# Cross attention rewritten: scores in four row groups, row sums from a column of ones in the values, and a new order of work

## The chip, the cores and the metric

The kernel runs on one core of one Trainium2 chip. The metric is device microseconds of one execution. TensorE (PE) multiplies, VectorE (DVE), ScalarE (ACT) and GpSimd (POOL) work on the results, and SyncE (SP) issues most transfers. PEld is TensorE's loading of weights, the operand that stays in the array while the other streams past.

## The reference, cut to what matters

The program is a perceiver block of two layers on 32 batch elements of 64 tokens with 256 features. The part in question is the cross attention of its second layer, on a context of 256 positions whose keys K and values V were projected earlier:

```python
# xn: layer norm of x; heads H = 16, head size 16
q = xn @ Wq.T + bq                     # (32, 64, 256)
scores = q_h @ K_h.T / sqrt(16)        # (32, 16, 64, 256)
scores += attn_mask                    # (64, 256), and -1e30 where the context is padding
p = softmax(scores, axis=-1)
x = x + (p @ V_h) @ Wo.T + bo
```

All data are float32.

## The kernel before, in words

Every stage is a function with a block of its own, and an all-engine barrier stands between two stages. `stage_delta_net` (L305) has, beside its own work, the projection of keys and values for all 16 token tiles (a tile is two batch elements) and writes them to DRAM: `kT_scr` with 128 features by 256 positions twice, and `v_scr` with 128 positions by 256 features twice. `stage_cross_attention` (L1563) reads them back.

In `stage_cross_attention` one batch element is one pass: `i` is the tile, `p` which of its two elements. First all queries are projected (L1640) and scaled (L1783). Then, for each pass:

- GpSimd copies the queries into `qm`, once per head with the other heads' features set to zero (L1747), since one matmul contracts over all 128 features.
- TensorE multiplies them with the keys, eight matmuls of 128 x 256 (`scores`, L1652). A matmul is two records in the trace.
- VectorE adds the mask and finds the row maxima (`logits`, L1805), one instruction per pair of heads, and negates the maxima (`negate`, L1813).
- ScalarE takes the exponentials and sums the rows (L1721).
- VectorE inverts the sums (L1795), and GpSimd multiplies the probabilities, 128 x 2048 of them, with the inverses (L1755).
- TensorE transposes them in four jobs of four (`transposes`, L1663; one record each) into PSUM banks 4 and 5. ScalarE copies the jobs of bank 4 (L1730), VectorE those of bank 5 (L1821).
- TensorE multiplies the transposed probabilities with the values: 16 matmuls at four column positions of the array, 32 columns of values as weights and 128 columns streaming (`values`, L1677).
- VectorE picks each head's half out and adds the bias (L1830, L1834).

Once a tile TensorE projects the output (L1685, L1686) and VectorE adds it to `x` (L1839). The order on each engine is the order of the code. TensorE's is `apply` (L1688): the scores of two passes on, the four transposes, the projection of the tile before, the values. The middle tiles run in hardware loops (`Fori`). Keys, padding rows and values are double buffered; SyncE loads keys and padding when `slot_free` tells that the scores of a pass were read, and values when the product before was made.

## Time and profile before

| what | us |
|---|---|
| median of three runs (2176.30 to 2184.57) | 2176.31 |
| profiled execution | 2180.41 |
| its span | 2178.6 |
| cross attention, from its first load (1157.24) to the end of its last addition | 334 |
| of it before the first transposes (1208.23) | 51 |
| one pass of the 32 | 8.9 |

The time of the profiled execution has 1.8 us outside its span. A timeline merges instructions of one line that follow each other, with their count; its times are from the start of the span. A group counts all instructions of one line. "128*32" is the part of the array used, rows by columns; "128x256 f32" is what streams. PEclk, the granted clock, is a share of 2.4 GHz.

### The profile page before, as it was taken

Reading aid. Unit: us, or ns where it says so; the run is one execution under the profiler, and the core shown is the slowest. Engines: PE = TensorE matmul, PEld = TensorE weight load, DVE = VectorE, ACT = ScalarE, POOL = GpSimd, SP = SyncE. Lnnn points to the kernel's source line nnn. Section 1 sums busy time; section 2 is a strip of 40 time slices with the busy share of each in tenths; the row PEclk is TensorE's granted clock in tenths of the full one; section 3 lists DMA queues with packets and bytes.
Section 4 is the critical chain, followed back from the end, with each engine's and each line's share of the span. In section 5 each row is a group of like instructions: output and inputs, shape, how many; then the busy total and the mean of one; then the engine's idle time right before and its main releaser. Section 6 shows DMA issues by size and latency. Waiting matters only on the chain. (4 is left out here: it accounts for less than half of the span.)

```text
span 2178.6 us, 35098 instructions
## 1 busy us (share of the span) xinstructions
PE 1572.8 (72%) x12895; PEld 1083.9 (50%) x12899; DVE 1105.0 (51%) x2407; ACT 644.6 (30%) x1286; POOL 473.5 (22%) x474
## 2 busy tenths in 40 slices
PE   5669989897483346999936788884789998587008
PEld 3336748575272234565522666662666766333003
DVE  5458495775613570000023677774354557544981
ACT  2243424333010001211101555562222222223531
POOL 0117062340300001323311666661000000000500
PEclk9868696886665557999977999997899999789559
DMA  9312032131110004423220122222201001000001
GB/s 326 95 29 98 31 84 74 40 117 40 40 59 25 17 0 136 116 75 99 67 49 28 58 61 61 61 64 77 72 20 39 19 19 40 1 0 0 0 0 39
DMA packets 125897, 124.00 MB, mean 57 GB/s; under 512 B 46427, under 2 KB 107108, under 8 KB 124773
## 3 DMA queue, kind: packets, MB, share of 16 engines
q1 hardware_dynamic: 99236, 90.09, 13.9%
q10 hardware_dynamic: 20416, 24.12, 3.2%
q0 software_dynamic: 6144, 8.39, 2.1%
q8 instruction: 70, 1.15, 0.2%
q14 instruction: 31, 0.25, 0.0%
HBM read 82.73 MB, written 31.46 MB: 52 GB/s over the span
## 5 line engine op out<-in xcount | busy, mean ns | idle before, releaser
L2357 POOL TENSOR_SCALAR ff_u<-ff_u 128x2048 f32<-128x2048 f32 x6 | 34.5, 5749 | 556.3 <-ACT ff_u L2330 556.3
L1652 PE MATMUL ca_ps<-ca_kT,ca_qm 128*128 128x256 f32 x512 | 127.1, 404 | 25.7 <-DVE ca_nmx L1813 21.4
L1721 ACT ACTIVATE ca_prob<-ca_lg,ca_nmx 128x256 f32<-128x256 f32 x256 | 126.9, 496 | 59.6 <-DVE ca_nmx L1813 57.4
L1755 POOL TENSOR_TENSOR ca_prob<-ca_prob,ca_rinv 128x1024 f32<-128x1024 f32 x64 | 119.8, 1893 | 102.3 <-DVE ca_rinv L1795 102.3
L1652 PEld LDWEIGHTS ca_ps<-ca_kT,ca_qm 128*128 128x128 f32 x512 | 100.3, 201 | 49.1 <-DVE ca_nmx L1813 21.4
L1465 PE MATMUL ex_ps_y<-ex_w,ex_hT 128*128 128x256 f32 x512 | 120.0, 388 | 0.9 <-ACT ex_hT L1491 0.9
L1454 PE MATMUL ex_ps_h<-ex_xiT,ex_w 128*128 128x512 f32 x256 | 113.8, 603 | 8.1 <-DMA ex_b<-in_L_ffn_b_dram 8.1
L1805 DVE CUSTOM_DVE_ANT_0 ca_lg<-ca_ps,ca_amb 128x256 f32<-128x256 f32 x256 | 93.0, 420 | 36.7 <-ACT ca_prob L1721 20.2
L1465 PEld LDWEIGHTS ex_ps_y<-ex_w,ex_hT 128*128 128x128 f32 x512 | 95.9, 192 | 21.8 <-issue 9.6
L1432 POOL DMA_INDIRECT moe_out_scr<-ex_yg,moe_idx_tab x32 | 50.4, 1575 | 209.5 <-DVE ex_yg L1512 202.2
L2294 PE MATMUL ff_ps<-main_xnT,main_ffn_wT 128*128 x192 | 84.4, 602 | 6.1 <-DVE main_xnT L2394 6.1
L1418 POOL DMA_INDIRECT ex_xi<-moe_xn_scr,moe_idx_tab x32 | 31.2, 974 | 260.8 <-issue 260.8
L1491 ACT ACTIVATE ex_hT<-ex_ps_h,ex_b 128x512 f32<-128x512 f32 x64 | 44.0, 687 | 145.4 <-PE ex_ps_h L1454 145.4
L1747 POOL TENSOR_TENSOR ca_qm<-ca_q,main_consts 128x512 f32<-128x512 f32 x64 | 70.5, 1122 | 70.9 <-DVE ca_q L1783 67.5
L1512 DVE TENSOR_SCALAR ex_yg<-ex_ps_y,moe_gate_tab 128x256 f32<-128x256 f32 x32 | 13.3, 477 | 141.7 <-PE ex_ps_y L1466 141.7
L1961 PE MATMUL sa_ps<-sa_xu,sa_wq 128*128 128x256 f32 x256 | 63.5, 405 | 29.8 <-DVE sa_xu L2092 15.1
L2284 PE MATMUL ff_ps<-main_consts,ff_col 128*1 128x128 f32 x5 | 1.8, 352 | 115.1 <-DVE ff_col L2370 115.1
L1454 PEld LDWEIGHTS ex_ps_h<-ex_xiT,ex_w 128*128 128x128 f32 x256 | 48.6, 193 | 69.3 <-issue 69.3
L642 PE MATMUL dn_ps<-dn_wv,dn_ctxT 128*128 128x256 f32 x256 | 61.1, 394 | 27.9 <-DVE main_x L1031 27.9
L1663 PE MATMUL ca_ps<-main_consts,ca_prob 128*128 128x128 f32 x512 | 71.7, 279 | 9.8 <-ACT ca_pT L1730 7.7
L1502 DVE COPY ex_xiT<-ex_ps_x 128x1024 f32<-128x1024 f32 x8 | 9.8, 1224 | 130.6 <-PE ex_ps_x L1444 130.6
L1539 PE MATMUL fm_ps<-main_consts,fm_xn 128*128 128x128 f32 x96 | 29.6, 440 | 60.4 <-DVE fm_xn L1549 59.6
(341 smaller groups left out, 3602.3 us busy)
## 6 DMA issues: line engine op xcount, KB each, us to landing
ex_w<-in_L_ffn_W_dram SPq DMA_DIRECT2D x16, 1024.0 KB
xa_ctxT<-in_ctxT_dram SPq DMA_DIRECT2D x32, 256.0 KB, 4.6
xa_ctxN<-in_ctx_dram SPq DMA_DIRECT2D x16, 512.0 KB, 6.1
kT_scr<-dn_kT ACTq DMA_DIRECT2D x16, 512.0 KB, 4.1
v_scr<-dn_v ACTq DMA_DIRECT2D x16, 512.0 KB, 4.9
ca_kT<-kT_scr SPq DMA_DIRECT2D x32, 256.0 KB, 2.7
ca_v<-v_scr SPq DMA_DIRECT2D x32, 256.0 KB, 2.6
sa_vs<-sa_v SPq DMA_DIRECT2D x16, 512.0 KB, 5.3
```

The costliest lines, as they stand in the source:

```text
L642: mm = nc.tensor.matmul(ps[:, 6 + b, k * D:(k + 1) * D], ctxT[:, i % 2, c, b, k * P:(k + 1) * P], wv[:, c, :], start=(c == 0), stop=(c == ...
L1432: pool.indirect_dma_start(out_scr, bass.IndirectOffsetOnAxis(ap=idx_tab[:, e, c:c + 1], axis=0), yg[:, e % 2, c, :], None, compute_op=ALU. ...
L1454: mm = nc.tensor.matmul(ps_h[:, k % 4, :], w1[:, p, f, k * P:(k + 1) * P], xiT[:, p, f, :], start=(f == 0), stop=(f == DC - 1))
L1465: nc.tensor.matmul(out, hT[:, k, c * P:(c + 1) * P], w2[:, p, k, :], start=(k == 0), stop=False)
L1652: mm = nc.tensor.matmul(ps[:, 2 * f + r // 2, (r % 2) * S2:(r % 2 + 1) * S2], qm[:, p, f, 2 * r:2 * r + 2], kT[:, p, f, :], start=True, st ...
L1663: mm = nc.tensor.transpose(ps[:, 4 + k % 2, (j * 2 + c) * P:(j * 2 + c + 1) * P], prob[:, p, 2 * k + j, c * P:(c + 1) * P], ident)
L1721: ins = nc.scalar.activation(prob[:, p, r], lg[:, p, r], ACT.Exp, bias=nmx[:, p, r:r + 1], accum_out=sums[:, p, r:r + 1])
L1747: ins = nc.gpsimd.tensor_tensor(qm[:, p, f], q[:, f, bass.ds(i * P + p * S, S)].unsqueeze(1).to_broadcast([P, 8, S]), consts[:, C_HEADSUM, ...
L1755: nc.gpsimd.tensor_tensor(half, half, rinv[:, p, f * 4:f * 4 + 4].unsqueeze(2).to_broadcast([P, 4, S2]), ALU.mult).then_inc(m["prob_ready" ...
L1805: ins = nc.vector.tensor_tensor_reduce(lg[:, p, f * 4 + r], ps[:, 2 * f + r // 2, (r % 2) * S2:(r % 2 + 1) * S2], amb[:, p], 1.0, -3e38, A ...
L1961: mm = nc.tensor.matmul(bank[:, 0:UT], w[:, c, f * P:(f + 1) * P], xu[:, p, c, :], start=(c == 0), stop=(c == DC - 1))
L2294: mm = nc.tensor.matmul(ps[:, n % 4, :], wT[:, c, n * P:(n + 1) * P], xnT[:, c, bass.ds(g * GT, GT)], start=(c == 0), stop=(c == DC - 1))
```

## The change

The stage is written anew, without loops in hardware.

- Scores: `qm` has two copies per pair of heads instead of eight, and each matmul contracts over the 32 features of one pair: four row positions of the array, `qm[32 * r:32 * r + 32]`, into four banks.
- The queries of a tile are projected two tiles ahead, within the passes, by four matmuls of 128 columns, and leave PSUM by ScalarE, negated and scaled; VectorE then looks for minima, and the exponential has scale -1, so that nothing is negated.
- The values have 17 columns a head, the last of them ones. The product has the transposed probabilities as weights (64 columns, one head) and the 17 columns streaming: 32 matmuls a pass. Its last column is the row sum. One reciprocal and one multiplication of 128 x 256 a tile normalise (`normalise`), after which the result is transposed (`turned`) and projected.
- The ones are written by VectorE at the start of `stage_delta_net`; ScalarE's copy of the values there leaves them alone, and `v_scr` grows from 256 to 272 columns.
- The padding rows of all passes come by one load; GpSimd forms masks from them (`rows`) and adds the output bias to `x`.
- PSUM banks 4 and 5 serve in turn five jobs a pass: four transposes and a projection or the like. Every logit and every exponential has its own semaphore step.
- SyncE loads values before the next keys, each after its own wait.

```diff
@@ stage_delta_net
-        v = s.sb("v", [P, 2, 2, D])
+        v = s.sb("v", [P, 2, 2, H * 17])
...
-                    ins = nc.scalar.copy(v[:, b], ps[:, 6 + b, :])
+                    ins = nc.scalar.copy(v[:, b].rearrange("p k (h x) -> p (k h) x", x=17)[:, :, 0:16],
+                                         ps[:, 6 + b, :].rearrange("p (h x) -> p h x", x=16))
...
+            nc.vector.memset(v[:].rearrange("p b k x -> p (b k x)"), 1.0).then_inc(m["set_ready"], 1)
@@ stage_cross_attention
+        def bank(n, job):
+            return 4 + (n * 5 + job) % 2
+        def weighted(t):
+            return ps[:, 6 + t % 2, 0:H * (HD + 1)].rearrange("p (h x) -> p h x", h=H)
+        # sync
+            sp.dma_start(pm[:], a["pad"].rearrange("i b s -> (i b) s").partition_broadcast(P)).then_inc(m["pm_in"], 16)
+            for n in range(NP):
+                t, p = divmod(n, 2)
+                if t:
+                    sp.wait_ge(m["s_made"], n - 1)
+                sp.dma_start(kT[:, p], kT_scr[t, p]).then_inc(kT_in[p], 16)
...
+                if t:
+                    sp.wait_ge(m["pv_made"], n - 1)
+                sp.dma_start(v[:, p], v_scr[t, p]).then_inc(v_in[p], 16)
+        # tensor
+            def scores(n):
+                pe.wait_ge(m["qm_ready"], n + 1)
+                pe.wait_ge(kT_in[n % 2], n // 2 * 16 + 16)
+                if n:
+                    pe.wait_ge(m["lg_ready"], n * PAIRS)
                 for f in range(DC):
                     for r in range(4):
-                        mm = nc.tensor.matmul(ps[:, 2 * f + r // 2, (r % 2) * S2:(r % 2 + 1) * S2], qm[:, p, f, 2 * r:2 * r + 2],
-                                              kT[:, p, f, :], start=True, stop=True)
+                        mm = nc.tensor.matmul(ps[:, r, f * S2:(f + 1) * S2], qm[32 * r:32 * r + 32, n % 2, f], kT[32 * r:32 * r + 32, n % 2, f, :],
+                                              start=True, stop=True)
...
+            def values(n):
+                t, p = divmod(n, 2)
+                pe.wait_ge(v_in[p], t * 16 + 16)
+                if t >= 2:
+                    pe.wait_ge(m["o_ready"], t - 1)
+                pe.wait_ge(m["pT_keptA"], n * 2 + 2)
+                pe.wait_ge(m["pT_keptD"], n * 2 + 2)
+                for h in range(H):
+                    for c in range(2):
+                        mm = nc.tensor.matmul(weighted(t)[p * S:(p + 1) * S, h], pT[:, h // 2, c, h % 2 * S:(h % 2 + 1) * S],
+                                              v[:, p, c, h * (HD + 1):(h + 1) * (HD + 1)], start=(c == 0), stop=(c == 1))
...
-                        for r in range(4):
-                            mm = nc.tensor.matmul(ps[32 * r:32 * r + 32, 6, f * P:(f + 1) * P], v[:, p, c, f * P + 32 * r:f * P + 32 * r + 32],
-                                                  pT[:, f * 4 + r, c], start=(c == 0), stop=(c == 1), tile_position=(0, 32 * r))
+            for n in range(NP):
+                t, p = divmod(n, 2)
+                for k in range(4):
+                    transposes(n, k)
+                if n + 2 < NP:
+                    scores(n + 2)
+                if p == 0 and t >= 2:
+                    free_bank(n, 4)
+                    project(t - 2, bank(n, 4))
+                if p == 1 and (t >= 1 or t + 2 < NT):
+                    free_bank(n, 4)
+                    if t >= 1:
+                        turned(t - 1, bank(n, 4))
+                    if t + 2 < NT:
+                        queries(t + 2, bank(n, 4))
+                values(n)
+        # scalar
+                    nc.scalar.activation(prob[:, n % 2, j], lg[:, n % 2, j], ACT.Exp, bias=mn[:, n % 2, j:j + 1],
+                                         scale=-1.0).then_inc(m["exp_ready"], 1)
+            def turned(t, b):
...
+                    ins = nc.scalar.activation(oT[:, f], ps[:, b, f * P:(f + 1) * P], ACT.Identity, bias=bv[:, f:f + 1])
+        # gpsimd
-                    nc.gpsimd.tensor_tensor(half, half, rinv[:, p, f * 4:f * 4 + 4].unsqueeze(2).to_broadcast([P, 4, S2]),
-                                            ALU.mult).then_inc(m["prob_ready"], 1)
+            def rows(n):
...
+                nc.gpsimd.tensor_scalar(pad[:], pm[:, n], 1e30, None, ALU.mult).then_inc(m["pad_ready"], 1)
+                pool.wait_ge(m["pad_ready"], n + 1)
+                nc.gpsimd.tensor_tensor(amb[:, n % 2], pad[:], am[:], ALU.subtract).then_inc(m["amb_ready"], 1)
...
+            for n in range(2):
+                rows(n)
+            for n in range(NP):
+                masks(n)
+        # vector
+            def normalise(t):
+                dve.wait_ge(m["pv_made"], t * 2 + 2)
+                nc.vector.reciprocal(rinv[:], weighted(t)[:, :, HD]).then_inc(m["rinv_ready"], 1)
...
+                nc.vector.tensor_tensor(o[:], weighted(t)[:, :, 0:HD], rinv[:].unsqueeze(2).to_broadcast([P, H, HD]),
+                                        ALU.mult).then_inc(m["o_ready"], 1)
+            for n in range(NP):
...
+                if more:
+                    logits(n + 1, 0, 2)
+                if p == 1 and t >= 2:
+                    update(t - 2, bank(n - 1, 4))
+                if more:
+                    logits(n + 1, 2, 4)
+                keep(n, 1)
+                if more:
+                    logits(n + 1, 4, 8)
+                keep(n, 3)
+                if p == 0 and t:
+                    normalise(t - 1)
```

TensorE before, the body of its loop: the two passes of a tile. L1652 are scores, L1663 transposes, L1685 and L1686 the projection, L1677 the values (32 columns of weights, 128 streaming).

```order
 L1652 MATMUL ca_ps<-ca_kT,ca_qm 128x256 x8
 L1694 ISA
 L1660 ISA
 L1663 MATMUL ca_ps<-main_consts,ca_prob 128x128 x8
 L1694 REGISTER_ALU
 L1660 REGISTER_ALU
 L1663 MATMUL ca_ps<-main_consts,ca_prob 128x128 x8
 L1682 ISA
 L1685 MATMUL ca_ps<-ca_wo,ca_oT 128x256 x2
 L1686 MATMUL ca_ps<-ca_bo,main_consts 128x256
```

TensorE after, two passes of the middle. L1670 are transposes, L1645 scores, L1690 the transposed output, L1634 the queries of a later tile, L1696 the projection, L1683 the values.

```order
 L1670 MATMUL ca_ps<-main_consts,ca_prob 128x128 x16
 L1645 MATMUL ca_ps<-ca_kT,ca_qm 128x256 x8
 L1690 MATMUL ca_ps<-main_consts,ca_o 128x128 x2
 L1634 MATMUL ca_ps<-main_xnT,ca_wq 128x128 x4
 L1683 MATMUL ca_ps<-ca_v,ca_pT 64x17 x32
 L1670 MATMUL ca_ps<-main_consts,ca_prob 128x128 x16
 L1645 MATMUL ca_ps<-ca_kT,ca_qm 128x256 x8
 L1696 MATMUL ca_ps<-ca_wo,ca_oT 128x256 x2
```

The scores now follow the transposes, the side jobs stand between scores and values, and the values are twice as many matmuls of a much smaller shape.

SyncE before, in its loop: the load of keys and padding rows of one pass, then the values of another.

```order
 L1614 DMA ca_kT<-kT_scr 128x512
 L1615 ISA
 L1615 DMA ca_pm<-in_pad_dram 128x256
 L1618 REGISTER_ALU
 L1620 REGISTER_ALU
 L1620 DMA ca_v<-v_scr 128x512
```

SyncE after, from the head of the stage to the first loads that wait.

```order
 L1613 DMA ca_pm<-in_pad_dram 128x8192
 L1618 DMA ca_kT<-kT_scr 128x512
 L1625 DMA ca_v<-v_scr 128x544
 L1618 DMA ca_kT<-kT_scr 128x512
 L1620 DMA ca_wo<-in_L_xattn_WoT_dram 128x2x256
```

The padding rows went to the head. Keys and values alternate, and the keys of a pass stand behind the values of the pass before, whose load waits for the product two passes before that one.

## Rows read from the trace of the kernel before

**Rows 1.** The page's first line, and its granted clock in 40 slices.

```profile
span 2178.6 us, 35098 instructions
...
PEclk9868696886665557999977999997899999789559
```

**Rows 2.** Stretch: us; busy of PE, PEld, DVE, ACT, POOL; clock; DMA, GB/s.

```profile
1190.00:1493.00 303.00, 251.20 (x2144) 198.33 (x2144) 208.33 (x817) 170.97 (x577) 186.29 (x126) 0.97 0.19 56
```

**Rows 3.** Timeline, one pass; start us, us, engine, line, what, [idle before <-releaser].

```profile
1306.32 3.72 PE L1652 MATMUL ca_ps<-ca_kT,ca_qm 128*128 128x256 f32 x16 [0.35 <-DVE ca_nmx L1813]
1309.88 1.04 PE L1663 MATMUL ca_ps<-main_consts,ca_prob 128*128 128x128 f32 x8
1311.15 1.20 PE L1663 MATMUL ca_ps<-main_consts,ca_prob 128*128 128x128 f32 x8 [0.24 <-ACT ca_pT L1730]
1313.43 1.08 PE L1677 MATMUL ca_ps<-ca_pT,ca_v 128*32 128x128 f32 x32 [1.07 <-DVE ca_pT L1821]
1315.20 0.48 PE L1652 MATMUL ca_ps<-ca_kT,ca_qm 128*128 128x256 f32 x1 [0.69 <-DVE ca_nmx L1813]
...
1312.39 0.69 DVE L1821 COPY ca_pT<-ca_ps 128x512 f32<-128x512 f32 x1 [0.75 <-PE ca_ps L1663]
1313.00 0.41 DVE L1805 CUSTOM_DVE_ANT_0 ca_lg<-ca_ps,ca_amb 128x256 f32<-128x256 f32 x1
1314.61 0.54 DVE L1813 TENSOR_SCALAR ca_nmx<-ca_mx 128x4 f32<-128x4 f32 x1 [0.16 <-DVE ca_mx L1805]
...
1311.85 0.58 ACT L1730 COPY ca_pT<-ca_ps 128x512 f32<-128x512 f32 x1 [0.75 <-PE ca_ps L1663]
```

**Rows 4.** PE timeline: first matmuls, first and last transposes, last product.

```profile
1162.64 3.78 PE L1640 MATMUL ca_ps<-main_xnT,ca_wq 128*128 x4 [6.64 <-DMA ca_am<-in_fside_SxS_dram]
...
1208.23 1.04 PE L1663 MATMUL ca_ps<-main_consts,ca_prob 128*128 128x128 f32 x8
...
1483.74 1.09 PE L1663 MATMUL ca_ps<-main_consts,ca_prob 128*128 128x128 f32 x8
1490.17 0.69 PE L1686 MATMUL ca_ps<-ca_bo,main_consts 1*128 1x256 f32 x2
```

**Rows 5.** Groups of cross attention; count, busy us, mean ns, idle before.

```profile
L1721 ACT ACTIVATE ca_prob<-ca_lg,ca_nmx 128x256 f32<-128x256 f32 x256 | 126.9, 496 | 59.6 <-DVE ca_nmx L1813 57.4 <-PE ca_ps L1663 0.2
L1839 DVE TENSOR_TENSOR main_x<-ca_ps,main_x 128x256 f32 x13 | 5.4, 412 | 0.0
```

**Rows 6.** SyncE timeline at the head; DMA part of the page.

```profile
1157.24 0.38 SPq L1607 DMA_DIRECT2D ca_wq<-in_L_xattn_WqT_dram  x1
1159.50 1.20 SPq L1609 DMA_DIRECT2D ca_am<-in_fside_SxS_dram  x2
...
ca_kT<-kT_scr SPq DMA_DIRECT2D x32, 256.0 KB, 2.7
```

**Rows 7.** DMA issues with sizes and us to landing.

```profile
main_x<-in_x_dram SPq DMA_DIRECT2D x4, 512.0 KB, 7.5
ex_moe<-moe_out_scr SPq DMA_DIRECT2D x1, 2048.0 KB, 8.2
```

**Rows 8.** A GpSimd group of near shape in another stage.

```profile
L396 POOL TENSOR_TENSOR dn_prod<-dn_Lg,dn_Ti 128x240 f32<-128x240 f32 x6 | 3.8, 634 | 0.5
```

**Rows 9.** PE timeline of narrow matmuls in other stages.

```profile
395.79 2.27 PE L577 MATMUL dn_ps<-dn_qkm,dn_sq 32*64 32x256 f32 x64 [1.03 <-DVE dn_var L1012]
...
481.09 3.63 PE L514 MATMUL dn_ps<-main_consts,dn_sq 128*128 128x8 f32 x32
...
239.87 7.01 PE L620 MATMUL dn_ps<-dn_xn,dn_qkd 64*64 64x16 f32 x128
```

**Rows 10.** Busy time by stretch, where narrow matmuls stand and after them.

```profile
353.00:357.00 4.00, 4.00 (x31) 3.80 (x30) 0.00 (x0) 1.07 (x2) 0.00 (x0) 1.00 0.29 77
360.00:387.00 27.00, 26.78 (x427) 22.57 (x425) 6.92 (x12) 12.38 (x20) 2.50 (x2) 0.50 0.03 9
90.00:660.00 570.00, 460.08 (x5663) 326.70 (x5666) 353.11 (x580) 193.10 (x284) 168.23 (x272) 0.76 0.20 58
```

More of the change, by code:

```diff
@@ new lines, in _ @@
+            queries(0, 4)
+            queries(1, 5)
+            scores(0)
+            scores(1)
+            pe.wait_ge(m["wo_in"], 48)
+            for n in range(NP):
+                t, p = divmod(n, 2)
+                for k in range(4):
+                    transposes(n, k)
[11 more added lines that the diff above has]
+                values(n)
@@ L1725, in copies @@
-            def copies(i, p):
-                n = i * 2 + p
-                act.wait_ge(m["pv_made"], n + 2)
-                for k in range(2):
-                    act.wait_ge(m["pT_made"], n * 2 + k + 1)
-                    nc.scalar.copy(pT[:, 4 * k:4 * k + 2], ps[:, 4, :]).then_inc(m["evacA"], 1)
-            for p in range(2):
-                exponentials(0, p)
-            with act.Fori(0, NT - 1) as i:
-                for p in range(2):
-                    copies(i, p)
-                    act.wait_ge(m["pT_madeD"], i * 4 + 2 * p + 2)
-                    exponentials(i + 1, p)
@@ L1739, in _, with queries @@
-            for p in range(2):
-                copies(NT - 1, p)
+            act.wait_ge(m["nbq_ready"], 1)
+            def queries(t, b):
+                act.wait_ge(m["q_made"], t + 1)
+                if t >= 2:
+                    act.wait_ge(m["qm_ready"], t * 2 - 2)
+                for f in range(DC):
+                    ins = nc.scalar.activation(q[:, t % 2, f], ps[:, b, D + f * P:D + (f + 1) * P], ACT.Identity, bias=nbq[:, f:f + 1], scale=-SCALE)
+                ins.then_inc(m["q_ready"], 1)
@@ new lines, in exponentials, with keep @@
+            def exponentials(n, j0, j1):
+                if n >= 2:
+                    act.wait_ge(m["pT_madeD"], n * 2 - 2)
+                for j in range(j0, j1):
+                    act.wait_ge(m["lg_ready"], n * PAIRS + j + 1)
+                    nc.scalar.activation(prob[:, n % 2, j], lg[:, n % 2, j], ACT.Exp, bias=mn[:, n % 2, j:j + 1],
+                                         scale=-1.0).then_inc(m["exp_ready"], 1)
+            def keep(n, k):
+                if n:
+                    act.wait_ge(m["pv_made"], n)
+                act.wait_ge(m["pT_madeA"], n * 2 + k // 2 + 1)
+                nc.scalar.copy(pT[:, 2 * k:2 * k + 2], ps[:, bank(n, k), :]).then_inc(m["pT_keptA"], 1)
@@ new lines, in turned @@
+            def turned(t, b):
+                act.wait_ge(m["oT_made"], t + 1)
+                act.wait_ge(m["q_made"], min(t + 4, NT))
+                if t:
+                    act.wait_ge(m["wo_made"], t)
+                for f in range(DC):
+                    ins = nc.scalar.activation(oT[:, f], ps[:, b, f * P:(f + 1) * P], ACT.Identity, bias=bv[:, f:f + 1])
+                ins.then_inc(m["oT_ready"], 1)
+            queries(0, 4)
+            queries(1, 5)
+            exponentials(0, 0, PAIRS)
@@ new lines, in _ @@
+            act.wait_ge(m["wo_in"], 48)
+            for n in range(NP):
+                t, p = divmod(n, 2)
+                more = n + 1 < NP
+                if more:
+                    exponentials(n + 1, 0, 2)
+                if p == 0:
+                    if t >= 2:
+                        turned(t - 2, bank(n - 1, 4))
+                    if 1 <= t and t + 1 < NT:
+                        queries(t + 1, bank(n - 1, 4))
+                if more:
+                    exponentials(n + 1, 2, 4)
+                keep(n, 0)
+                if more:
+                    exponentials(n + 1, 4, 6)
+                keep(n, 2)
+                if more:
+                    exponentials(n + 1, 6, 8)
@@ L1884, in _, with logits @@
-            update(NT - 1)
+            dve.wait_ge(m["w_in"], 64)
+            nc.vector.tensor_scalar(nbq[:], bq[:], -SCALE, None, ALU.mult).then_inc(m["nbq_ready"], 1)
+            def logits(n, j0, j1):
+                if j0 == 0:
+                    dve.wait_ge(m["amb_ready"], n + 1)
+                    if n >= 2:
+                        dve.wait_ge(m["exp_ready"], (n - 1) * PAIRS)
+                    dve.wait_ge(m["s_made"], n + 1)
+                for j in range(j0, j1):
+                    nc.vector.tensor_tensor_reduce(lg[:, n % 2, j], ps[:, j % 4, j // 4 * S2:(j // 4 + 1) * S2], amb[:, n % 2],
+                                                   1.0, 3e38, ALU.add, ALU.min, mn[:, n % 2, j:j + 1]).then_inc(m["lg_ready"], 1)
```

330 lines of the change are left out of this document (111 added, 219 removed).

## The prediction, made before the changed kernel was run

> **What bounds the kernel now.** I began with the page's slices of the granted clock and the span [rows 1], then took the time by stretch [rows 2], the timeline of one pass [rows 3], and the two ends of the stage [rows 4]. A pass is the work of one batch element (two per token tile, 32 in all); the stretch in question holds nothing but cross attention, so the chain that ended last, which lies wholly in the feed forward at the end of the program, says nothing of it. The stages meet at barriers, and what this one gains or loses the whole program gains or loses.
>
> In 1190 to 1493 us TensorE is busy 251.2 of 303 us at a mean clock of 0.97 [rows 2]. In one pass the scores start at 1306.32 and the next ones at 1315.20: 8.88 us [rows 3]. The same comes from the ends: 31 passes between the first transposes at 1208.23 and the last pass's at 1483.74, 8.89 each [rows 4]. The reader is to see the ring in rows 3: scores 3.72 us, eight transposes, a copy by ScalarE, the other eight, VectorE's copy at 1312.39, then its four logits from 1313.00, the negated maxima at 1314.61 (0.54), and only then the next scores. The values product (1.08) stands beside the logits. So TensorE and one VectorE stretch of about 3 us take turns, and 3.72 of the 8.88 us are scores. The span is 2178.6 us [rows 1], the profiled execution 2180.4, the median of the runs 2176.3, so 4.1 less than the execution against which I sum.
>
> **The head.** Before, seven loads are issued from 1157.24 to 1160.7 [rows 6]; all queries are projected, and the first transposes come at 1208.23 [rows 4]. After, TensorE needs four loads, issued by about 1159.4, and starts near 1161.2 (before, its first matmul is at 1162.64, 1.9 us past the last issue's end at 1160.7). Then the padding rows of all passes (1 MB instead of 32 KB each) must land, since POOL forms the masks before the first masked queries. 512 KB took 7.5 us and 2048 KB 8.2 [rows 7], a small load 2.7 [rows 6]; from 1160 I take 6, so 1166. POOL's four row operations at 0.63 [rows 8] and two of half that size and less, 0.4 each (an estimate), give 1169.4. Scores (at the low clock, 1.7 with their drain about 2.1), eight logits at 0.344 (four of them fill the time from 1313.00 to 1314.45, where the 0.16 idle before 1314.61 begins [rows 3]; less 0.08 for the last reading), 2.8, and the second scores give the first transposes at about 1176.5. That is 31.7 us earlier. The bounds of the load, 2.7 and 8.2, move this by 3 us down and 2 up.
>
> **One pass at the upper clock.** I count from the end of a values product. Eight transposes need 0.87 (1.04 with the drain [rows 3]); ScalarE's copy 0.58, VectorE's 0.69, then the other eight: done at 2.4. Two things end later. VectorE's last four logits, behind its first copy, are done at 1.75 + 4 x 0.344 = 3.1. And SyncE issues the values load first, then the keys load (the new order of its queue): 0.1 + 0.43, then 2.7 to landing [rows 6], so 3.3 to 3.6 where the two loads run together. Scores start at 3.4. They are eight matmuls on 32 of 128 rows each, at four row positions. The nearest row is L577, which also uses row quarters: 64 records of 256 columns in 2.27 us [rows 9], where 16 such records on full rows take 3.72 [rows 3], so these would take 14.9 one by one. It has also two column halves; taking a factor of four alone, 3.46 / 4 = 0.86, and with the hand-over 1.0. Between come, in turn, an output projection (four records at 0.216, 0.86) and a transposed output with the queries of a later tile (two at 0.11, eight at 0.112), 1.0 on average.
>
> The values product is 32 matmuls, 64 records, each with 64 columns of weights and only 17 to stream, all into one half of the columns, so that nothing runs beside anything. Rows bound it from both sides: L1677, weights of 32 columns, 32 records in 1.08 [rows 3], 34 ns each, would give 2.2 us; L514, weights of 128 columns and 8 to stream, 32 records in 3.63 [rows 9], 113 ns each, gives 7.2. The latter row shows that the weights set the pace. Half the columns is 57 to 58 ns, and I take 3.7 us, 2.7 more than now. Scores save 2.7. Sum of a pass: 3.4 + 1.0 + 1.0 + 3.7, with 0.13 for hand-overs 9.23.
>
> ScalarE stays inside: eight exponentials at no more than 0.50 [rows 5], two copies of 0.58, and four small ones in two passes, 5.8 at most. VectorE: 2.8 of logits, 1.4 of copies, about 0.5 of normalising and adding, 4.7. POOL loses two multiplications of 1024 columns a pass. None is near 9.2, and the gains there are hidden by TensorE. 31 x (9.23 - 8.88) = +10.9.
>
> **The tail.** Now 7.5 us from the last transposes to the end [rows 4, 5]; after, the pass itself (4.0 to the values, 3.8 for them), then reciprocal, product, transposes, bias, projection and addition in a chain of about 3.3: 11.1, +3.6. The strided copy of values in the earlier stage and 6% more bytes in its store have the same instruction counts; I take nothing, beside its DMA waits. At the upper clock in all: -31.7 + 10.9 + 3.6 = -17.2, and 2180.4 - 17.2 = 2163.2.
>
> **The clock.** It is the term that decides. In 353 to 357 the clock is 1.00; then narrow matmuls follow, TensorE is busy 26.78 of 27 us from 360 to 387, and the clock is at 0.50, which is 1.2 of the 2.4 GHz [rows 10]. So a busy engine isn't enough: what it does is narrow, 16 columns on a part of the array. The present stage is nearly all wide work and stands at 0.97 [rows 2]. After the change 3.7 of each 9.2 us are matmuls of 17 columns into half the array, and the scores use a quarter of the rows at a time. Where the two kinds alternate, in 90 to 660, the mean is 0.76 [rows 10]. I take 0.78: the low level for 44% of a pass of 10.3, 4.5 us. Some 80% of that is TensorE's own work, of which half is lost, 1.8; the waits for copies and for the keys, 1.8 a pass, swallow about 0.7. That leaves 1.1 a pass, 31 x 1.1 = +34.
>
> Here a rule weighs against this. The Trainium skill, "TensorE: Matmul & The Clock Gate", section "Why this matters for your kernels", says that matmuls kept going without long gaps keep the clock up. By it this term would be nothing, since no gap of the new pass is longer than now; the time of that is the first rival's. The row of 360 to 387 doesn't bear it out.
>
> **The sum.** -17.2 + 34 = +17: 2197.4 for the profiled execution, 2193 against the median.
>
> **The rivals.** First, faster: the clock holds at the upper level, since transposes, projections and scores in every pass are wide. For it: 0.97 now, with gaps in each pass. Against: rows 10. Time 2163.2, or 2159. It decides as long as the clock costs under 17.2 / 31 = 0.55 us a pass. Second, the clock stays low once it has fallen, as it did over 27 us there. At 1.2 GHz L620, 64 columns of weights, two at a time, takes 7.01 for 128 records [rows 9], so one at a time 110 ns, 7.0 for the values; with 4.0 for the transposes' part (the 2.4 above with 1.7 of matmuls twice as long, less what the copies hide), 1.7 of scores and 1.9 of the rest, the doubles of 0.86 and 1.0, 14.6 a pass, +5.4 x 31 = +166: 2329, or 2325. Against it: wide work in each pass brought the clock back in 90 to 660. Third, the row quarters don't run side by side: scores stay at 3.5, +2.6 x 31 = +81 on the upper clock, 2240 by the median, more with the clock; the L577 row speaks against.
>
> The Trainium skill, same page, section "Part 3: Packing small matmuls", gives 3.07 for four row groups, where I take four. By it the scores would take 0.27 us more a pass, some 8 us in all, an estimate from that page.
>
> **How the numbers follow.** 0.57 for the forecast (2178 to 2225 by the median as its own range, for clock costs of 0.6 to 2 us a pass), 0.25 for the first rival, 0.08 for the second, 0.06 for the third, 0.04 for others. The bounds of the values product (2.2 and 7.2 us) would move the time by -46 and +108; near 3.7 lies the row that it scales from, so I keep 10% of it, 12 us each way. The range is 2154 to 2250: it takes in the first rival and most of the third. A difference within 0.5%, 11 us, is about what can't be told from none. The first rival lies mostly beyond -0.5%: faster 0.24. The low end of the forecast and the high end of that rival give same 0.18, the rest is slower, 0.58.
>
> **What the profile would show.** Scores in about 1.0 us for 16 records; the values line's 64 records a pass in 3.7 at a clock of 1 and 7 at 0.5; the stage's granted clock near 0.78; the first transposes near 1176; scores that wait for the keys' DMA. The prediction is wrong if the clock is above 0.9 in the stage, or at 0.5 throughout, or if the values records come closer together than 50 ns.

## The result and the profile after

The changed kernel takes 2209.0 us (median of four runs, 2197.9 to 2220.6) against 2177.7 before: ratio 1.0138, 95% interval 1.0081 to 1.0195. It is slower by 31 us, where 17 were forecast (2193, range 2154 to 2250). The profiled execution takes 2210.7 us, its span 2208.9; that of before is 30.3 shorter [rows 1].

First the page of the changed kernel, the parts that answer to rows 1, and the group of the values product:

```profile
span 2208.9 us, 35952 instructions
...
PEclk9868795986765558999967888885799999689559
...
L1683 PE MATMUL ca_ps<-ca_v,ca_pT 128*64 128x17 f32 x2048 | 137.5, 218 | 0.5 <-DVE ca_pT L1843 0.5
```

The clock of slices 23 to 27 was 9 in each before and is 8 now. The values product is the group to look at: 2048 matmul records with almost no idle time before them (0.5 us). A mean of 218 ns says how long one record is underway, not how fast they follow each other. For that the timeline is read; start us, us, engine, line, what, [idle before <-releaser]. Head, one pass and end of the stage:

```profile
1160.83 0.38 SPq L1609 DMA_DIRECT2D ca_wq<-in_L_xattn_WqT_dram  x1
1163.02 0.59 SPq L1613 DMA_DIRECT2D ca_pm<-in_pad_dram  x1
1168.26 0.87 POOL L1804 TENSOR_SCALAR ca_pad<-ca_pm 128x256 f32<-128x256 uint8 x1 [44.86 <-DMA ca_pm<-in_pad_dram]
1172.46 2.09 PE L1645 MATMUL ca_ps<-ca_kT,ca_qm 32*128 32x256 f32 x16 [4.07 <-POOL ca_qm L1796]
...
1179.76 1.97 PE L1670 MATMUL ca_ps<-main_consts,ca_prob 128*128 128x128 f32 x8
...
1337.39 1.10 PE L1670 MATMUL ca_ps<-main_consts,ca_prob 128*128 128x128 f32 x8
1337.86 0.43 SPq L1618 DMA_DIRECT2D ca_kT<-kT_scr  x1
1338.79 1.22 PE L1670 MATMUL ca_ps<-main_consts,ca_prob 128*128 128x128 f32 x8 [0.29 <-ACT ca_pT L1750]
1340.24 0.42 DVE L1836 CUSTOM_DVE_ANT_0 ca_lg<-ca_ps,ca_amb 128x256 f32<-128x256 f32 x1
1340.92 1.15 PE L1645 MATMUL ca_ps<-ca_kT,ca_qm 32*128 32x256 f32 x16 [0.92 <-DMA ca_kT<-kT_scr]
1342.00 0.44 PE L1690 MATMUL ca_ps<-main_consts,ca_o 128*128 128x128 f32 x2
1342.27 1.06 PE L1634 MATMUL ca_ps<-main_xnT,ca_wq 128*128 128x128 f32 x8
1343.26 3.91 PE L1683 MATMUL ca_ps<-ca_v,ca_pT 128*64 128x17 f32 x64
1347.09 1.09 PE L1670 MATMUL ca_ps<-main_consts,ca_prob 128*128 128x128 f32 x8
...
1504.71 3.94 PE L1670 MATMUL ca_ps<-main_consts,ca_prob 128*128 128x128 f32 x16
...
1509.59 6.98 PE L1683 MATMUL ca_ps<-ca_v,ca_pT 128*64 128x17 f32 x64 [0.49 <-DVE ca_pT L1843]
1516.49 2.08 PE L1696 MATMUL ca_ps<-ca_wo,ca_oT 128*128 128x256 f32 x4
1518.68 0.42 DVE L1857 TENSOR_TENSOR main_x<-ca_ps,main_x 128x256 f32<-128x256 f32 x1 [9.24 <-PE ca_ps L1696]
1519.02 0.25 DVE L1847 RECIPROCAL ca_rinv<-ca_ps 128x16 f32<-128x16 f32 x1
...
1523.50 0.42 DVE L1857 TENSOR_TENSOR main_x<-ca_ps,main_x 128x256 f32<-128x256 f32 x1 [3.70 <-PE ca_ps L1696]
```

Between 1337.39 and 1347.09 the clock is at its upper level, and the reader sees where a pass of 9.70 us goes: 3.53 to the start of the scores (transposes, copies, and at the end 0.92 of waiting for the keys, issued at 1337.86 behind the values load), 1.08 for the scores, 1.26 for the transposed output and the queries, 3.83 for the values. In rows 3 it was 3.72 of scores and a values product of 1.08. In the last product the same 64 records take 6.98 us. Behind it comes first the projection of the tile before (1516.49), then VectorE's addition of that (1518.68), and only then the last reciprocal (1519.02): from the end of the product to the end of the stage it is 7.4 us.

The clock by stretch: us; busy of PE, PEld, DVE, ACT, POOL; clock; DMA, GB/s. First most of the stage, then two neighbouring stretches in its middle, then its end:

```profile
1180.00:1490.00 310.00, 283.81 (x3063) 241.91 (x3062) 139.23 (x589) 151.62 (x360) 77.27 (x131) 0.86 0.17 52
1332.20:1356.00 23.80, 21.35 (x273) 18.27 (x266) 11.16 (x48) 11.90 (x28) 6.12 (x11) 1.00 0.15 47
1356.10:1362.90 6.80, 6.45 (x43) 5.17 (x41) 2.67 (x10) 2.77 (x6) 0.00 (x0) 0.50 0.26 82
1489.00:1524.00 35.00, 31.12 (x200) 25.99 (x198) 6.50 (x19) 5.28 (x13) 0.00 (x0) 0.50 0.03 9
```

Before, the mean was 0.97 [rows 2]. Now the clock goes up and down between its two levels, and at the end of the stage it stays at 1.2 GHz for the last passes, while TensorE is busy 31.12 of 35 us. TensorE is busy 0.90 of the stretch at 1.00 and 0.95 of that at 0.50. This alone doesn't say what brought the clock down, since a slower TensorE has less to wait for (0.35 us ahead of the scores at 1361.30, instead of 0.92).

The sum of the result: from the first load to the first transposes the stage takes 18.9 us instead of 51.0 [rows 4, 6], -32.1. The 31 passes go from 8.89 to (1504.71 - 1179.76) / 31 = 10.48, +49.4. From the last transposes to the end of the last addition it is 19.2 instead of 7.6, +11.6. That makes +29.0. The stages ahead of this one ended 3.6 us later, those behind it took 2.3 less, in all 30.3.

### The profile page after: what moved, and what is told of

Its sections match the earlier page's. It is cut to its first block and busy times, and to the rows that moved or that the text cites. A ratio compares the mean times of both kernels' runs of the same rounds, so it can differ in the third digit from the quotient of the medians.

```text
span 2208.9 us, 35952 instructions
## 1 busy us (share of the span) xinstructions
PE 1626.8 (74%) x14019; PEld 1153.6 (52%) x14019; DVE 1040.7 (47%) x2209; ACT 635.9 (29%) x1094; POOL 369.5 (17%) x490
## 5 line engine op out<-in xcount | busy, mean ns | idle before, releaser
L1743 ACT ACTIVATE ca_prob<-ca_lg,ca_mn 128x256 f32<-128x256 f32 x256 | 115.5, 502 | 81.9 <-DVE ca_mn L1836 81.7
L1683 PEld LDWEIGHTS ca_ps<-ca_v,ca_pT 128*64 128x64 f32 x2048 | 134.2, 149 | 9.0 <-issue 7.3
L1683 PE MATMUL ca_ps<-ca_v,ca_pT 128*64 128x17 f32 x2048 | 137.5, 218 | 0.5 <-DVE ca_pT L1843 0.5
L1843 DVE COPY ca_pT<-ca_ps 128x512 f32<-128x512 f32 x64 | 44.1, 689 | 152.3 <-PE ca_ps L1670 152.2
L1670 PE MATMUL ca_ps<-main_consts,ca_prob 128*128 128x128 f32 x512 | 99.0, 355 | 5.4 <-ACT ca_pT L1750 5.4
L1670 PEld LDWEIGHTS ca_ps<-main_consts,ca_prob 128*128 128x128 f32 x512 | 75.0, 180 | 21.7 <-ACT ca_pT L1750 13.8
L632 PE MATMUL dn_ps<-dn_ctxT,dn_wk 128*128 128x512 f32 x128 | 69.2, 691 | 4.5 <-ACT dn_kT L744 4.5
```

Source lines behind the costliest of these rows:

```text
L632: mm = nc.tensor.matmul(ps[:, 4 + f, :], wk[:, c, f * P:(f + 1) * P], ctxT[:, i % 2, c], start=(c == 0), stop=(c == DC - 1))
L1670: mm = nc.tensor.transpose(ps[:, bank(n, k), (j * 2 + c) * P:(j * 2 + c + 1) * P], prob[:, n % 2, 2 * k + j, c * P:(c + 1) * P], ident)
L1683: mm = nc.tensor.matmul(weighted(t)[p * S:(p + 1) * S, h], pT[:, h // 2, c, h % 2 * S:(h % 2 + 1) * S], v[:, p, c, h * (HD + 1):(h + 1) * ...
L1743: nc.scalar.activation(prob[:, n % 2, j], lg[:, n % 2, j], ACT.Exp, bias=mn[:, n % 2, j:j + 1], scale=-1.0).then_inc(m["exp_ready"], 1)
```

## The experiments

Theory: the loss is the values product, twice: its 2.7 us more a pass on TensorE, which decides the pass, and the clock, which it lowers. The row groups are a gain. Rivals: the row groups do not pay or are what lowers the clock; the order of SyncE's loads; any clock loss is a matter of idle time. Each was timed in three rounds against the kernel before on the same chip, but not all on one chip: the medians of the kernel before were 2175.2 to 2179.6 us, so a few us between two runs say nothing.

| run | us | ratio to before (95%) | us a pass |
|---|---|---|---|
| the change | 2209.0 | 1.0138 (1.0081 to 1.0195) | 10.48 |
| before, with row groups | 2128.8 | 0.9778 (0.9755 to 0.9802) | 7.45 |
| change, full rows | 2284.7 | 1.0473 (1.0421 to 1.0524) | 12.87 |
| change, keys first | 2218.1 | 1.0183 (1.0155 to 1.0212) | 10.79 |
| change, column halves | 2119.9 | 0.9737 (0.9712 to 0.9761) | 8.00 |
| halves, not alternating | 2194.8 | 1.0067 (1.0044 to 1.0090) | 10.08 |
| change, wide fill | 2210.6 | 1.0143 (1.0097 to 1.0190) | 10.74 |
| change, side job between | 2208.2 | 1.0108 (1.0055 to 1.0162) | 10.86 |
| both of these | 2183.8 | 1.0043 (1.0026 to 1.0059) | 9.76 |
| change, half the values early | 2150.9 | 0.9866 (0.9835 to 0.9896) | 9.03 |
| halves, keys first | 2108.3 | 0.9679 (0.9654 to 0.9704) | 7.52 |
| the same, values a pass later | 2099.3 | 0.9648 (0.9617 to 0.9678) | 6.81 |
| the last, other order | 2109.1 | 0.9683 (0.9658 to 0.9709) | 7.46 |

A pass is, as in rows 4, the time from the first transposes to those of the last pass, by 31, in the profiled execution.

### The kernel before with row groups alone

```diff
-        qm = s.sb("qm", [P, 2, DC, 8, S])
+        qm = s.sb("qm", [P, 2, DC, 2, S])
...
-                        mm = nc.tensor.matmul(ps[:, 2 * f + r // 2, (r % 2) * S2:(r % 2 + 1) * S2], qm[:, p, f, 2 * r:2 * r + 2],
-                                              kT[:, p, f, :], start=True, stop=True)
+                        mm = nc.tensor.matmul(ps[:, r, f * S2:(f + 1) * S2], qm[32 * r:32 * r + 32, p, f],
+                                              kT[32 * r:32 * r + 32, p, f, :], start=True, stop=True)
```

> The kernel before with one part of the change: scores from row quarters (two masked copies per pair, four banks), all else as it was. Theory A (the loss lies in the values product and what it does to the clock, the row groups are a gain): scores take 1.15 us a pass instead of 3.72, the ring becomes 6.3, but VectorE is busy 6.1 to 6.4 us a pass and ends it at 6.5 to 7.0; clock stays at 0.93 or more; 31 x (8.89 - 6.8) = 65 less, about 2113 us. Theory B (a quarter of the rows is too little work, and this lowers the clock): mean clock of the stage 0.85 or less, and half of the gain is lost, about 2145 us.

Measured: 2128.8 us, 49 less than before. The clock (TensorE busy 125.56 of 170 us) and the pass in the timeline of TensorE:

```profile
1210.00:1380.00 170.00, 125.56 (x1522) 88.71 (x1526) 137.63 (x574) 118.68 (x411) 104.20 (x92) 0.95 0.25 72
```

```profile
1245.96 0.66 PE L1663 MATMUL ca_ps<-main_consts,ca_prob 128*128 128x128 f32 x4 [0.24 <-ACT ca_pT L1730]
1247.59 0.66 PE L1663 MATMUL ca_ps<-main_consts,ca_prob 128*128 128x128 f32 x4 [0.97 <-DVE ca_pT L1821]
1248.09 1.03 PE L1685 MATMUL ca_ps<-ca_wo,ca_oT 128*128 128x256 f32 x4
...
1250.97 1.15 PE L1652 MATMUL ca_ps<-ca_kT,ca_qm 32*128 32x256 f32 x16 [0.22 <-DVE ca_nmx L1813]
```

Scores take what theory A said, and the clock is 0.95 where theory B had 0.85 or less, so B falls: quarter rows alone hardly lower it (0.97 before). The time lies between the two forecasts all the same, since the pass came to 7.45, not 6.8. VectorE is busy 0.81 of the time, and TensorE's waits end with it twice, once (0.97) for a copy that stands behind four logits in the code's order. This one part of the change gives a faster kernel; what was lost came with the other parts.

### The change with full rows

```diff
-                        mm = nc.tensor.matmul(ps[:, r, f * S2:(f + 1) * S2], qm[32 * r:32 * r + 32, n % 2, f], kT[32 * r:32 * r + 32, n % 2, f, :],
+                        mm = nc.tensor.matmul(ps[:, r, f * S2:(f + 1) * S2], qm[:, n % 2, f, 2 * r:2 * r + 2], kT[:, n % 2, f, :],
```

> The changed kernel with the row groups undone: eight masked copies, contraction over 128 rows. Theory A: scores 3.7 us at the upper clock, 2.6 more a pass; the added work is wide, so the clock rises from 0.86 and gives back most of its 0.9 us a pass; net +1.7 to +2.6 a pass, 2262 to 2290 us. Theory B (row groups lower the clock): the clock is back at 0.97 and the pass is 12.1 throughout, 2262; if the row groups were not concurrent to begin with, no change, 2209.

Measured: 2284.7 us, within theory A's range, though the clock, which it had rise, did not:

```profile
1180.00:1420.00 240.00, 224.98 (x1874) 195.38 (x1875) 85.82 (x367) 94.35 (x225) 73.97 (x85) 0.86 0.13 41
```

```profile
1215.24 3.69 PE L1645 MATMUL ca_ps<-ca_kT,ca_qm 128*128 128x256 f32 x16 [0.36 <-DVE ca_mn L1836]
1218.86 3.91 PE L1683 MATMUL ca_ps<-ca_v,ca_pT 128*64 128x17 f32 x64
```

The pass is 2.4 us longer, about the 2.5 by which the scores grew (3.62 instead of 1.08 at the upper clock). Both theories had the clock rise with 2.5 us of wide work more, and it stayed at 0.86. So wide work elsewhere in the pass did not buy the clock back. That the row groups run side by side is shown: 3.62 us, start to start, against 1.08.

### Keys ahead of values

```diff
-                if t:
-                    sp.wait_ge(m["s_made"], n - 1)
-                sp.dma_start(kT[:, p], kT_scr[t, p]).then_inc(kT_in[p], 16)
+                if n == 0:
+                    sp.dma_start(kT[:, 0], kT_scr[0, 0]).then_inc(kT_in[0], 16)
+                if n + 1 < NP:
+                    if n + 1 >= 2:
+                        sp.wait_ge(m["s_made"], n)
+                    sp.dma_start(kT[:, 1 - p], kT_scr[(n + 1) // 2, 1 - p]).then_inc(kT_in[1 - p], 16)
```

> The changed kernel with one move on SyncE: the keys of the next pass are issued ahead of the values load, so that they no longer wait for a values product. Theory A: the scores then wait for VectorE's last logits, 3.2 us into a pass at the upper clock instead of 3.5; 0.3 us a pass, 6 to 10 us in all, about 2201. Rival: the two loads only change places, and now the values come late or the clock takes it back: no change, 2209.

Measured: 2218.1; its interval overlaps that of the change, so no gain, and perhaps a loss. From its timeline:

```profile
1365.65 1.10 PE L1673 MATMUL ca_ps<-main_consts,ca_prob 128*128 128x128 f32 x8
...
1369.07 1.15 PE L1648 MATMUL ca_ps<-ca_kT,ca_qm 32*128 32x256 f32 x16 [0.81 <-DVE ca_mn L1839]
```

The wait for the keys is gone, and VectorE's last logits end 0.1 us ahead of where the keys were: scores start 3.42 into the pass, not 3.53. The removed wait was hardly longer than the one beneath it: a pass wholly at the upper clock takes 9.59 us, in the change 9.62. But only 4 of the first 30 passes are such, in the change 8, and the mean clock of the stretch 1180 to 1420 was 0.79, lower than the change's 0.86. The theory's 6 to 10 us are not there.

### Column halves

The head decides the half, and two neighbouring matmuls never share one (ScalarE's copy of the transposed output puts the heads back in order):

```diff
-                for h in range(H):
-                    for c in range(2):
-                        mm = nc.tensor.matmul(weighted(t)[p * S:(p + 1) * S, h], pT[:, h // 2, c, h % 2 * S:(h % 2 + 1) * S],
-                                              v[:, p, c, h * (HD + 1):(h + 1) * (HD + 1)], start=(c == 0), stop=(c == 1))
+                for k in range(H // 2):
+                    for c in range(2):
+                        for g in range(2):
+                            h = g * 8 + k
+                            mm = nc.tensor.matmul(weighted(t)[g * S:(g + 1) * S, p * 8 + k], pT[:, h // 2, c, h % 2 * S:(h % 2 + 1) * S],
+                                                  v[:, p, c, h * (HD + 1):(h + 1) * (HD + 1)], start=(c == 0), stop=(c == 1))
```

> The changed kernel with heads 0 to 7 on the left half of the columns and heads 8 to 15 on the right, taken alternately, so that neighbouring matmuls of the values product could run side by side. Theory A (the loading of 64 columns of weights sets the pace, 58 ns a record, one after the other): 3.7 us a product as now, 2209 within noise. Rival (they follow each other because all go to one half): 1.9 to 2.2 us a product, 1.6 less a pass, 50 less, 2160 or lower.

Measured: 2119.9 us, 89 less than the change and 58 less than before. The theory on the loading of weights falls outright:

```profile
1215.79 2.05 PE L1685 MATMUL ca_ps<-ca_v,ca_pT 128*64 128x17 f32 x64
1217.76 1.09 PE L1670 MATMUL ca_ps<-main_consts,ca_prob 128*128 128x128 f32 x8
1219.15 1.21 PE L1670 MATMUL ca_ps<-main_consts,ca_prob 128*128 128x128 f32 x8 [0.29 <-ACT ca_pT L1752]
1221.39 1.15 PE L1645 MATMUL ca_ps<-ca_kT,ca_qm 32*128 32x256 f32 x16 [1.03 <-DMA ca_kT<-kT_scr]
```

```profile
1210.00:1420.00 210.00, 175.86 (x2690) 143.36 (x2686) 121.26 (x509) 131.77 (x313) 68.91 (x117) 0.97 0.22 70
```

64 records in 1.97 us, start to start, instead of 3.83, and the clock is 0.97. Weights of 64 columns, bound for different halves, are loaded and used side by side: in the trace the first two loads start 7 ns apart (1215.785 and 1215.792), and each takes 133 ns. The rival had the reason but only 50 us: at the upper clock a pass is 1.86 us shorter (7.76 for 9.62), and the clock, which the rival left as it was, gives back 0.6 us more a pass and shortens the end of the stage from 19.2 us to 10.8. The Trainium skill, "TensorE: Matmul & The Clock Gate", section "Why this matters for your kernels", says of matmuls with few output rows that they should land in different column groups; the trace agrees, with 1.97 against 3.83.

### The halves one after the other

Same places, other order (`for g` is the outermost loop).

> Heads 0 to 7 on the left half of the columns and 8 to 15 on the right as in the run of column halves, but issued one half after the other, so that neighbours share a half. Theory (it is the alternation that lets two run at once): 3.7 us a product, pass as in the changed kernel, about 2209. Rival (something else of that layout made it fast, the outputs' places or the shorter rows of the banks): 1.9 us a product and 2120.

```profile
1386.62 3.70 PE L1685 MATMUL ca_ps<-ca_v,ca_pT 128*64 128x17 f32 x64
1390.26 2.08 PE L1670 MATMUL ca_ps<-main_consts,ca_prob 128*128 128x128 f32 x10
```

3.64 us a product and 2194.8 us: it is the alternation, which is worth 75 of the 89 us. The rival falls. The 0.2 us that the product is shorter than 3.83 lie where the order goes from one half to the other: there nine records start within 0.26 us (1388.220 to 1388.481), and elsewhere they start every 58 ns, which fits the first of the new half running beside the last of the old.

### What holds the clock

Four runs have the values all in one half, 3.8 us of them a pass. In the first, two matmuls of 128 x 240 fill the idle time ahead of the scores:

```diff
                 if n + 2 < NP:
+                    for z in range(2):
+                        nc.tensor.matmul(ps[:, 6 + t % 2, S2 + 16:S2 + 256], ident, prob[:, n % 2, z, 0:240], start=True, stop=True)
                     scores(n + 2)
```

> The changed kernel with two added matmuls of 128 x 240 a pass, whose result nobody reads, issued by TensorE between the transposes and the scores, where it stood idle for 0.9 us (they need 0.8 at the upper clock). Theory (the clock falls for want of wide work, and costs 0.9 us a pass): the stage's clock rises from 0.86 to 0.95 or more, the pass goes from 10.48 to about 9.7, 20 to 25 us less, 2185 to 2190. Rival (the narrow values product brings it down whatever else is done, or the pass would have been as long anyway): clock 0.86, time 2209 or more.

In the second the product is broken in two:

```diff
+                values(n, 0)
                 if p == 0 and t >= 2:
                     free_bank(n, 4)
                     project(t - 2, bank(n, 4))
...
-                values(n)
+                values(n, 1)
```

> The changed kernel with the same instructions in another order on TensorE: scores, values of heads 0 to 7, then the side job (projection, or transposed output and queries), then values of heads 8 to 15. Nothing is added, and no engine waits for less. Theory U (the clock falls because of the 3.8 us of narrow matmuls without a break; wide work elsewhere in the pass did not help): clock of the stage from 0.84 to 0.95 or more, pass 9.6 to 9.8 instead of 10.5, about 2185. Rival S (it is the share of narrow work in a pass, however it lies): clock 0.84, pass and time unchanged, 2209.

In the third its first half is moved into the idle time (`values(n, 0)` ahead of `scores(n + 2)`):

> The changed kernel with the values of heads 0 to 7 ahead of the scores, where TensorE waited 0.9 us for VectorE and the keys, and those of heads 8 to 15 behind the side job. Theory U: no narrow stretch is longer than 1.9 us, clock 0.95 or more; pass 2.5 to the transposes' end, 1.9, 1.1, 1.1, 1.9 = 8.5 to 8.7, so 2145 to 2155. Rival S: the fill brings 0.9 us of the ring, but the share of narrow work rises and the clock stays at 0.85 or below: pass 9.6 or more, 2180.

The fourth has the edits of the first two:

> Both edits that were of no use alone: the values product in two halves around the side job, and the two added wide matmuls (unused results) in the 0.9 us of idle ahead of the scores. No part of the ring gets shorter, so what it gains is the clock's. Theory C (the clock wants the gap filled and the narrow stretch broken, as where the values' first half went ahead of the scores): clock 0.95 or more, pass 9.6 to 9.8, about 2185. Rival (there it was the scores between the halves, or the shorter pass): clock 0.80 to 0.86, 2209.

The same stretch of the change and of the four, in that order, one fence each:

```profile
1210.00:1420.00 210.00, 192.40 (x2059) 163.83 (x2058) 92.35 (x390) 100.57 (x240) 53.08 (x90) 0.86 0.17 53
```

```profile
1210.00:1420.00 210.00, 206.97 (x2128) 176.52 (x2124) 90.20 (x380) 98.77 (x236) 53.13 (x90) 0.85 0.16 51
```

```profile
1210.00:1420.00 210.00, 189.54 (x1924) 161.95 (x1923) 86.27 (x362) 94.92 (x223) 47.81 (x81) 0.83 0.16 50
```

```profile
1210.00:1420.00 210.00, 202.94 (x2506) 174.20 (x2504) 111.29 (x468) 121.41 (x290) 65.08 (x111) 1.00 0.20 64
```

```profile
1210.00:1420.00 210.00, 200.88 (x2311) 170.81 (x2310) 100.91 (x424) 110.90 (x262) 58.35 (x99) 1.00 0.19 58
```

Filling alone changed nothing (0.85, TensorE busy 0.99 of the time, 2210.6), so the clock is not low for want of work on TensorE. Breaking alone didn't raise the mean either (0.83, 2208.2): theory U, as put there, falls. The mean hides something, though: 14 of the first 30 passes ran wholly at the upper clock (8 in the change), and others took up to 15.4 us. Both together hold the upper clock (1.00) and give 2183.8, 25 less than the change (21 by the ratios to the kernel before), in passes of 9.6 to 9.8. At the upper clock a pass of the change is no longer than that, 9.62 (this run does 0.8 us more work a pass, and the scores start 3.45 us into the pass shown below, for 3.53), so these 21 to 25 us are the clock's. And with half the values early the share of narrow work in a pass is the highest of the four, the clock is 1.00, the passes are 8.61 and 8.81 in turn and the time is 2150.9, so rival S falls too. Here is a pass of the fourth:

```profile
1301.97 2.04 PE L1683 MATMUL ca_ps<-ca_v,ca_pT 128*64 128x17 f32 x32
1303.94 1.13 PE L1697 MATMUL ca_ps<-ca_wo,ca_oT 128*128 128x256 f32 x4
1305.00 2.04 PE L1683 MATMUL ca_ps<-ca_v,ca_pT 128*64 128x17 f32 x32
1306.97 1.09 PE L1670 MATMUL ca_ps<-main_consts,ca_prob 128*128 128x128 f32 x8
1308.36 1.22 PE L1670 MATMUL ca_ps<-main_consts,ca_prob 128*128 128x128 f32 x8 [0.29 <-ACT ca_pT L1754]
1309.41 0.98 PE L1711 MATMUL ca_ps<-ca_prob,main_consts 128*128 128x240 f32 x4
1310.42 1.15 PE L1645 MATMUL ca_ps<-ca_kT,ca_qm 32*128 32x256 f32 x16
```

### Towards a faster version

Column halves with keys first:

> Column halves taken alternately, and the keys ahead of the values load. With the halves alone the scores wait for the keys in both kinds of pass (starts 3.63 and 3.86 us into it) and VectorE's last logits are done at 3.2 to 3.4. Theory: 0.3 us a pass less, 8 to 10 us, about 2111. Rival (as without the halves, where the same move gained nothing): 2120.

Measured 2108.3, 11.6 less than the halves alone. The number of the theory is met, its reason only in part. The scores waited up to 1.03 for the keys and now wait 0.81 for VectorE's last logits: they start 3.41 into a pass instead of 3.54 (the median), and passes are 7.52 and 7.72 in turn for 7.66 and 7.84 in the steady part, some 4 us in 31 passes and not 8 to 10. The rest is the clock, 1.00 in 1210 to 1400: with the halves alone four passes fell partly to the low level (0.70 to 0.83) and took 9.2 to 10.5 us, now none behind the first does. The same edit brought as little at the upper clock in the change (the scores started 0.1 us sooner), and there the clock was lower, not higher; why it went one way here and the other way there is not shown. A wait is worth the distance to the next one, here 0.1 us both times.

The values product one pass later, between the second and the third transposes job, from a second buffer:

```diff
-                for k in range(4):
-                    transposes(n, k)
+                transposes(n, 0)
+                transposes(n, 1)
+                if n:
+                    values(n - 1)
+                transposes(n, 2)
+                transposes(n, 3)
```

> Column halves, keys first, and the values product one pass later, between the second and the third transposes job, from a second buffer of transposed probabilities. Theory: TensorE's pass is then a sum with little waiting: transposes 1.8, values 1.9, scores 1.1, side jobs 1.1, hand-overs, 6.2 to 6.5 instead of 7.8; ScalarE is busy 5.2 and no bound; 31 x 1.4 = 43 less, 2070 to 2080. Rival (the logits or ScalarE end the pass anyway, since the scores already waited for VectorE): 7.4 or more, 2105 to 2115.

```profile
1250.72 1.09 PE L1676 MATMUL ca_ps<-main_consts,ca_prob 128*128 128x128 f32 x8
1251.74 1.15 PE L1648 MATMUL ca_ps<-ca_kT,ca_qm 32*128 32x256 f32 x16
...
1253.98 0.60 PE L1676 MATMUL ca_ps<-main_consts,ca_prob 128*128 128x128 f32 x4
1255.61 0.66 PE L1676 MATMUL ca_ps<-main_consts,ca_prob 128*128 128x128 f32 x4 [1.02 <-ACT ca_q L1747]
```

2099.3 us by the median (2086.5 to 2107.4), and the profiled execution is the fastest of these: passes of 6.58 and 7.25 in the steady part, 6.81 over all. The rows show the scores right behind the transposes, without a wait, and what is late now: the second job waits 1.0 us for ScalarE to read the queries out of its bank. The forecast of 2070 to 2080 was not reached. By the pass 31 x 0.71 = 22 us less than the run above were due, the medians differ by 9 and the intervals overlap. Only one execution has a profile by stage, but each has a mean granted clock: 0.820 in this one, 0.810 to 0.813 in the three slower ones. The attempt to pass by the 1.0 us, the product between the first and second job:

> The version with column halves and values one pass later, with the product between the first and the second transposes job instead of the second and third. There TensorE waited 1.0 us every other pass for ScalarE to read queries out of the bank of the second job. Theory: this wait goes, the third and fourth job follow the second with 0.3 of waiting; passes of 7.25 and 6.58 become 6.5 each, 31 x 0.4 = 12 less, about 2087. Rival: ScalarE (5.1 busy of 6.9) and VectorE's copy of the second job, now later, end the pass, and the time is the same, 2099.

It was 2109.1 and passes of 7.52 and 7.72, those of the run without the delay. VectorE's copy of the second job now comes behind the product, and the next four logits and the scores behind this copy: the wait ahead of the scores is back (0.81). The rival had the reason; its time was 10 us too low.

## Why the prediction was right or wrong

**Head: right.** 18.9 us from first load to first transposes; predicted was 1176.5 - 1157.2 = 19.3. Within it two small misses cancel: the padding rows were there 7.4 us after the first load for 8.8, and GpSimd took 4.2 us from there to the first scores for 3.4.

**Row groups: right, the size a little off.** 1.08 us for the scores where 1.0 was put. The Trainium skill's factor of 3.07 ("TensorE: Matmul & The Clock Gate", section "Part 3: Packing small matmuls") gave 1.27; the measured one lies between.

**Values product: right in size and in reason.** 3.83 with its hand-over for 3.7 and 0.13, at 58 ns a record, all in one half of the columns. The run with alternating halves shows that all going to one half is the reason; that the weights set the 58 ns was taken from the row of another stage, and no run here tests it apart. My later expectation, that the loading of the weights would keep the pace with halves too, was wrong.

**A pass at the upper clock: 9.62 on the average of its two kinds (9.54 and 9.70) for 9.23.** Of the 0.39 missing, 0.15 is the start of the scores (3.55 for 3.4), 0.08 the scores, 0.16 the side jobs (1.16 for 1.0): 12 us over 31 passes. That the keys' load ends the wait is so, but VectorE stood 0.1 behind it.

**The clock: right in direction and near in size.** Clock 0.86 against 0.78, cost 10.48 - 9.62 = 0.86 a pass against 1.1, 27 us against 34. Over the 31 passes the mean was 0.84, so the low level held 3.3 us of a pass where 4.5 were put, and each of them cost 0.26 us, about as put (0.24). The pair of edits that held the clock measures 21 to 25 us from outside. The rule of the Trainium skill by which matmuls kept going without long gaps keep the clock up ("TensorE: Matmul & The Clock Gate", section "Why this matters for your kernels") had given the first rival, 2159; the trace disagrees, most plainly with 31.12 of 35 us busy at 0.50, where TensorE never waited longer than 1.3 us. What was taken as its cause, the share of narrow work, is not the whole of it: the run with the highest share of it held 1.00.

**The tail is the step that failed in size:** +11.6 for +3.6. Two things were missing. It was reckoned at the upper clock, and the clock term counted 31 passes only, but the clock was at 0.50 through the whole of it. And the chain of 3.3 us behind the last product left out a job: the projection of the tile before and its addition, which stand ahead of the last reciprocal. The run with halves and keys first has the same end of the stage at the upper clock: 10.8 us, of which the values product is 2.0 and the chain behind it 5.3. With 3.8 for the product this makes 12.7 for the 11.1 forecast, so about 1.6 us of the miss is the sum at the upper clock, mostly that job, and some 6.5 the clock: 4.9 us instead of 3.5 to the values, 6.9 instead of 3.8 for them, 7.4 instead of 5.3 behind them. With +12 for the passes, -7 for the clock and +8 for the tail (and 0.4 less by the head) the sum goes from +17 to +29.

**What is left open:** 3.6 us in the stages ahead, which were put at nothing. The delta-net stage, with the strided copy, took 601.3 before and 603.3 after, but 599.3 to 602.8 in the other runs with that copy and 597.8 in the one without it. This is not told apart: the first load of this stage comes at 1156.1 to 1159.4 in the other runs of the new stage, on both sides of the 1157.2 of before, and the kernel before and its version with row groups, which are the same up to there, differ by 3.3 us themselves (1157.2 and 1153.9). Nor is it known why it takes both a filled gap and a broken product to hold the clock, only that it does.

## What to carry to other kernels

Issue neighbouring narrow matmuls to different rows or columns of the array: the values product cost 3.8 us in one half and 2.0 with the halves in turn, and the clock came back with it. Read the granted clock beside the busy share, and pass by pass, since a mean hides that some passes are whole and others slow. Reckon the tail of a stage at the lower level too, and follow every job in its queues. Look how far behind a wait the next one stands before removing it. A rewrite has parts of both signs: one alone gave -49 us, the whole +31.

## What was not expected of the hardware

Matmuls with 64 columns of weights and 17 to stream follow each other at 58 ns in one half of the columns and at 31 ns on the average when halves alternate, loading of weights included. The clock stayed at 0.86 when 2.5 us of wide matmuls were added to each pass (full rows), and went to 1.00 when 0.8 us were added and the narrow product was broken by about 1 us of wide work. With the clock going up and down, four executions of the changed kernel spread over 23 us (2197.9 to 2220.6), and their mean granted clock goes with it (0.807 in the fastest, 0.795 in the slowest), against 3 us for halves with keys first (2107.0 to 2110.3), where nearly all passes were at the upper clock.
